# Attention block on eight cores: five tiles in the first block, softmax transposed by DMA, attention times v in four quadrants

## What was changed

- The first block holds five tiles instead of four (`R = 5` buffers of xnT, qT and v; kT only 3), with new orders for all engines; the gate's products now come first.
- Eight staging slots instead of five: two of their own, six laid over the buffers of kT, exp, its transpose, attention and its transpose, and `s_bf`, before those are in use.
- The transpose of the softmax numerators goes from TensorE (`PT`, copied out by ScalarE in `PTe`) to a DMA transpose (`dP`) on SyncE's queue, for tiles 0 to 14; tile 15 keeps `PT`.
- `av` uses all four quadrants of the array. Half of v must then lie on the other partitions: two DMAs per tile (`dv`, 64 KB each) copy it into `v2_sb`. The columns of v's weights are reordered on the host to match.
- For tile 15 the transpose of the attention output is done by TensorE (`aT`, copied by ScalarE in `aTe`) instead of a DMA, its gating by VectorE instead of GpSimd, and its result is stored in two halves.
- In the new order `av` of a steady tile stands five dense products after its `sc`, instead of four and `PT`.

```diff
-R = 4
-NQ = 4
-NS = 5
+R = 5
+RK = 3
+NQ = 5
+NOWN = 2
+NS = NOWN + 6
...
 PE_ORDER (a steady tile)
-sc.9 k0.10 k1.10 PT.9 p0.8 p1.8 av.9 v0.10 v1.10 f0.10 f1.10 q0.11 q1.11
+sc.9 k0.10 k1.10 p0.8 p1.8 v0.10 av.9 v1.10 f0.10 f1.10 q0.11 q1.11
 PE_ORDER (the first and the last of it)
-xnT.0 q0.0 xnT.2 xnT.1 q0.2 q0.1 xnT.3 f0.0 f0.3 q0.3 q1.1
+xnT.1 xnT.0 f0.0 xnT.2 f0.1 f0.2 xnT.4 xnT.3 f0.4 f0.3 q0.0
-v0.15 av.14 v1.15 p0.13 p1.13 f0.15 sc.15 f1.15 p0.14 p1.14 PT.15 av.15 p0.15 p1.15
+f0.15 sc.15 f0.14 f1.15 p1.14 PT.15 f1.14 av.15 p0.14 aT.15 p0.15 p1.15
 SP_ORDER (its beginning, and a steady tile)
-stq.7 stq.1 c.0 stq.9 stq.0 stq.2 x.0 stq.3 x.1 x.2 x.3
+x.0 c.0 stf.1 stf.3 stf.2 x.1 x.2 stf.0 stq.0 x.3 stq.1 x.4
-x.14 dx.12 dq.11 dk.11 y.9 da.10
+dq.11 dP.10 dx.12 dk.11 dv.11 y.9 da.10 x.15
...
+                elif name == 'dP':
+                    sync.wait_ge(done_s, max(CS[('ex0', t)], CS[('ex1', t)]))
+                    if t >= 2:
+                        sync.wait_ge(done_t, CT[('av', t - 2)])
+                    sync.dma_start_transpose(out=PT_sb[t % 2][:, :].rearrange("p (c j) -> p c j", j=128),
+                                             in_=E_sb[t % 2][:, :]).then_inc(turned_by_dma[name][t % 4], 16)
+                elif name == 'dv':
+                    if t >= 2:
+                        sync.wait_ge(done_t, CT[('av', t - 2)])
+                    sync.wait_ge(done_s, max(CS[('vE0', t)], CS[('vE1', t)]))
+                    sync.dma_start(out=v2_sb[t % 2][0:64, :], in_=v_sb[t % R][64:128, 0:512]).then_inc(v_swapped[t % 2], 16)
+                    sync.dma_start(out=v2_sb[t % 2][64:128, :], in_=v_sb[t % R][0:64, 512:1024]).then_inc(v_swapped[t % 2], 16)
...
             def e_av(t):
-                tensor.wait_ge(done_s, CS[('PTe', t)])
+                if ('PTe', t) in CS:
+                    tensor.wait_ge(done_s, CS[('PTe', t)])
+                else:
+                    wait_turned(tensor, 'dP', t)
                 tensor.wait_ge(done_s, max(CS[('vE0', t)], CS[('vE1', t)]))
+                tensor.wait_ge(v_swapped[t % 2], 32 * (t // 2 + 1))
                 free_c(('av', t))
                 for c in range(8):
                     for r in range(2):
                         for w in range(2):
...
+                            if r == w:
+                                v = v_sb[t % R][r * 64:(r + 1) * 64, r * 512 + c * 64:r * 512 + c * 64 + 64]
+                            else:
+                                v = v2_sb[t % 2][r * 64:(r + 1) * 64, c * 64:c * 64 + 64]
...
-                                                start=True, stop=True, tile_position=(w * 64, w * 64))
+                                                lhsT=PT_sb[t % 2][r * 64:(r + 1) * 64, f:f + 64], rhs=v,
+                                                start=True, stop=True, tile_position=(r * 64, w * 64))
...
+            def e_aT(t):
+                tensor.wait_ge(done_v, max(CV[('aE0', t)], CV[('aE1', t)]))
+                free_t(('aT', t))
+                for c in range(8):
+                    ins = tensor.transpose(out=P_T[bank_t[('aT', t)]][:, c * 128:(c + 1) * 128],
+                                           in_=a_sb[t % 2][:, c * 128:(c + 1) * 128], identity=eye[:, :])
```

More of the change, by code:

```diff
@@ L24 @@
 NG = 5
-R = 4
-NQ = 4
-NS = 5
+R = 5
[3 more added lines that the diff above has]
+NS = NOWN + 6
+RS = 6
 QK = ('q0', 'q1', 'k0', 'k1')
@@ L40 @@
[L40 to L44, removed]
@@ L45 @@
-p1.14 PT.15 av.15 p0.15 p1.15
+xnT.1 xnT.0 f0.0 xnT.2 f0.1 f0.2 xnT.4 xnT.3 f0.4 f0.3 q0.0 q0.1 q0.4 v0.1 v0.3 v0.4 q0.3 v0.0 q0.2 q1.2 q1.0 q1.1
+q1.3 qT.2 v0.2 qT.0 v1.4 v1.3 q1.4 qT.1 v1.0 f1.0 f1.3 qT.4 f1.4 v1.1 f1.2 qT.3 v1.2 f1.1 k0.0 k0.2 k0.4 k0.1 k0.3
+k1.0 k1.3 k1.2 k1.1 kT.0 k1.4 sc.0 xnT.5 kT.3 kT.1 q0.5 sc.1 k0.5 av.0 kT.2 v1.5 sc.2 v0.5 kT.4 av.1 p1.0 sc.3 p0.0
+q1.5 av.2 p1.1 p0.1 sc.4 k1.5 p1.2 av.3 p0.2 f0.5 av.4 f1.5 p0.3 p0.4 p1.4 sc.5 p1.3 k0.6 k1.6 q1.6 v0.6 f0.6 av.5
+f1.6 q0.6 q1.7 q0.7 p1.5 v1.7 k1.7 p0.5 sc.6 v1.6 v0.7 f0.7 f1.7 av.6 k0.7 q0.8 q1.8 p1.6 p0.6 k0.8 sc.7 k1.8 v0.8
@@ new lines @@
+v1.8 f0.8 av.7 f1.8 q0.9 q1.9 sc.8 k0.9 k1.9 p0.7 p1.7 v0.9 v1.9 av.8 f0.9 f1.9 q0.10 q1.10 sc.9 k0.10 k1.10 p0.8 p1.8
+v0.10 av.9 v1.10 f0.10 f1.10 q0.11 q1.11 sc.10 k0.11 k1.11 p0.9 p1.9 v0.11 av.10 v1.11 f0.11 f1.11 q0.12 q1.12 sc.11
+k0.12 k1.12 p0.10 p1.10 v0.12 av.11 v1.12 f0.12 f1.12 q0.13 q1.13 sc.12 k0.13 v0.13 p1.11 f0.13 k1.13 v1.14 av.12
+p0.11 f1.13 q1.14 p0.12 q0.14 sc.13 k1.14 v1.13 k0.14 q0.15 k0.15 av.13 p1.12 q1.15 v0.14 sc.14 k1.15 p1.13 v1.15
+p0.13 av.14 v0.15 f0.15 sc.15 f0.14 f1.15 p1.14 PT.15 f1.14 av.15 p0.14 aT.15 p0.15 p1.15
@@ L55 @@
[L55 to L59, removed]
@@ new lines @@
+xnTe.4 xnTe.3 si0.4 sq0.0 si0.3 lq0.0 sq0.1 eq0.0 sq0.4 lq0.1 eq0.1 lq0.4 eq0.4 vE0.1 vE0.3 vE0.4 sq0.3 lq0.3 vE0.0
+eq0.3 sg.7 sq0.2 sq1.2 lq0.2 eq0.2 sg.5 lq1.2 sq1.0 eq1.2 sq1.1 lq1.0 eq1.0 sq1.3 lq1.1 eq1.1 vE0.2 lq1.3 eq1.3 sg.4
+vE1.4 vE1.3 sq1.4 sg.6 lq1.4 vE1.0 eq1.4 si1.0 si1.3 si1.4 vE1.1 si1.2 vE1.2 si1.1 sk0.0 lk0.0 sk0.2 ek0.0 sk0.4 lk0.2
+ek0.2 sk0.1 lk0.4 ek0.4 lk0.1 sk0.3 ek0.1 lk0.3 sk1.0 ek0.3 sk1.3 lk1.0 lnx.5 ek1.0 rsx.5 lk1.3 sk1.2 ek1.3 sk1.1
+kTe.0 lk1.1 lk1.2 ek1.1 sk1.4 ek1.2 xnTe.5 ex1.0 ex0.0 kTe.1 kTe.3 lk1.4 sq0.5 ex0.1 ex1.1 ek1.4 lq0.5 sk0.5 eq0.5
@@ new lines @@
+kTe.2 vE1.5 ex0.2 ex1.2 lk0.5 vE0.5 ek0.5 kTe.4 ex1.3 ex0.3 sq1.5 lq1.5 eq1.5 ex0.4 ex1.4 sk1.5 lk1.5 ek1.5 si0.5
+si1.5 lnx.6 rsx.6 ex0.5 ex1.5 sk0.6 lk0.6 sk1.6 ek0.6 sq1.6 lnx.7 lk1.6 rsx.7 ek1.6 lq1.6 vE0.6 eq1.6 si0.6 si1.6
+lnx.8 sq0.6 sq1.7 rsx.8 lq0.6 eq0.6 lq1.7 sq0.7 eq1.7 lq0.7 eq0.7 vE1.7 sk1.7 lk1.7 ek1.7 ex1.6 ex0.6 vE1.6 vE0.7
+si0.7 si1.7 lnx.9 sk0.7 rsx.9 sq0.8 lk0.7 ek0.7 lq0.8 sq1.8 eq0.8 lq1.8 eq1.8 sk0.8 ex0.7 ex1.7 lk0.8 sk1.8 ek0.8
+vE0.8 lk1.8 ek1.8 vE1.8 si0.8 si1.8 lnx.10 sq0.9 rsx.10 sq1.9 lq0.9 eq0.9 lq1.9 eq1.9 sk0.9 ex0.8 ex1.8 sk1.9 lk0.9
@@ new lines @@
+ek0.9 lk1.9 ek1.9 vE0.9 vE1.9 si0.9 si1.9 lnx.11 sq0.10 rsx.11 sq1.10 lq0.10 eq0.10 ex0.9 lq1.10 eq1.10 sk0.10 ex1.9
+sk1.10 lk0.10 ek0.10 lk1.10 ek1.10 vE0.10 vE1.10 si0.10 si1.10 lnx.12 sq0.11 rsx.12 sq1.11 lq0.11 eq0.11 ex0.10 lq1.11
+eq1.11 sk0.11 ex1.10 sk1.11 lk0.11 ek0.11 lk1.11 ek1.11 vE0.11 vE1.11 si0.11 si1.11 lnx.13 sq0.12 rsx.13 sq1.12 lq0.12
+eq0.12 ex0.11 lq1.12 eq1.12 sk0.12 ex1.11 sk1.12 lk0.12 ek0.12 lk1.12 ek1.12 vE0.12 vE1.12 si0.12 si1.12 lnx.14 sq0.13
+rsx.14 sq1.13 lq0.13 eq0.13 ex0.12 lq1.13 eq1.13 sk0.13 ex1.12 vE0.13 lk0.13 ek0.13 si0.13 sk1.13 lk1.13 vE1.14 ek1.13
@@ new lines @@
+qTe.0 qTe.2 mq1.3 qTe.1 rq1.4 mq1.4 wr.10 qTe.4 wr.15 wr.11 wr.13 wr.14 rk0.0 wr.12 rk0.2 mk0.0 rk0.4 mk0.2 rk0.1
+mk0.4 rk0.3 mk0.1 bn.5 rk1.0 agg.5 mk0.3 rk1.3 mk1.0 xn.5 mk1.3 rk1.2 rk1.1 qTe.3 mx1.0 mk1.1 mx0.0 mk1.2 sm1.0 sm0.0
+rk1.4 rcp.0 mx0.1 mx1.1 rq0.5 sm0.1 sm1.1 aE1.0 rcp.1 aE0.0 mk1.4 mq0.5 mx0.2 mx1.2 rk0.5 sm0.2 sm1.2 aE1.1 aE0.1
+rcp.2 mk0.5 sb1.0 mx1.3 mx0.3 sb0.0 sm0.3 sm1.3 aE0.2 rq1.5 rcp.3 aE1.2 sb1.1 mq1.5 sb0.1 mx0.4 mx1.4 sm0.4 sm1.4
+rk1.5 rcp.4 qTe.5 aE0.3 mk1.5 aE1.3 sb0.2 sb1.2 aE0.4 aE1.4 kTv.5 bn.6 agg.6 sb0.3 xn.6 sb0.4 sb1.4 mx0.5 mx1.5 sm0.5
@@ new lines @@
+sm1.5 sb1.3 rcp.5 rk0.6 bn.7 mk0.6 rk1.6 agg.7 rq1.6 xn.7 mk1.6 mq1.6 aE0.5 aE1.5 bn.8 agg.8 kTv.6 rq0.6 rq1.7 xn.8
+mq0.6 mq1.7 rq0.7 sb1.5 mq0.7 qTe.6 rk1.7 sb0.5 mx1.6 mx0.6 mk1.7 sm1.6 sm0.6 qTe.7 rcp.6 bn.9 agg.9 aE0.6 aE1.6 rk0.7
+xn.9 rq0.8 mk0.7 rq1.8 mq0.8 sb1.6 mq1.8 sb0.6 kTv.7 mx0.7 mx1.7 rk0.8 sm0.7 sm1.7 rk1.8 mk0.8 qTe.8 mk1.8 rcp.7 bn.10
+aE0.7 aE1.7 agg.10 kTv.8 rq0.9 xn.10 rq1.9 mq0.9 mx0.8 mx1.8 mq1.9 rk0.9 sm0.8 rk1.9 sb0.7 mk0.9 mk1.9 sm1.8 qTe.9
+rcp.8 sb1.7 bn.11 agg.11 kTv.9 aE0.8 aE1.8 rq0.10 mx0.9 rq1.10 mq0.10 mx1.9 mq1.10 rk0.10 xn.11 rk1.10 mk0.10 sb0.8
@@ new lines @@
+mk1.10 sm0.9 sb1.8 sm1.9 qTe.10 rcp.9 bn.12 aE0.9 kTv.10 aE1.9 agg.12 rq0.11 mx0.10 rq1.11 mq0.11 mx1.10 mq1.11 rk0.11
+xn.12 rk1.11 mk0.11 sb0.9 mk1.11 sm0.10 sb1.9 sm1.10 qTe.11 rcp.10 bn.13 aE0.10 kTv.11 aE1.10 agg.13 rq0.12 mx0.11
+rq1.12 mq0.12 mx1.11 mq1.12 rk0.12 xn.13 rk1.12 mk0.12 sb0.10 mk1.12 sm0.11 sb1.10 sm1.11 qTe.12 rcp.11 bn.14 aE0.11
+kTv.12 aE1.11 agg.14 rq0.13 mx0.12 rq1.13 mq0.13 mx1.12 mq1.13 rk0.13 xn.14 sm0.12 mk0.13 sb1.11 sm1.12 qTe.13 rcp.12
+rk1.13 aE0.12 aE1.12 sb0.11 mk1.13 bn.15 agg.15 rq1.14 kTv.13 sb0.12 xn.15 mq1.14 mx0.13 mx1.13 rq0.14 sm0.13 sm1.13
@@ L103 @@
+wm.9 ws.9 wm.10 ws.10 wm.15 ws.15 wm.11 ws.11 wm.13 ws.13 wm.14 ws.14 dp1.13 wm.12 ws.12 gm1.0 ga1.0 gm0.0 ga0.0 gm1.1
+ga1.1 gm0.1 ga0.1 gm0.2 gm1.2 ga0.2 ga1.2 gm0.3 ga0.3 gm0.4 gm1.4 ga0.4 ga1.4 gm1.3 ga1.3 gm1.5 ga1.5 gm0.5 ga0.5
+gm1.6 ga1.6 gm0.6 ga0.6 gm0.7 ga0.7 gm1.7 ga1.7 gm0.8 ga0.8 gm1.8 ga1.8 gm0.9 ga0.9 gm1.9 ga1.9 gm0.10 ga0.10 gm1.10
+ga1.10 gm1.11 ga1.11 gm0.11 ga0.11 gm0.12 ga0.12 gm1.12 ga1.12 gm1.13 ga1.13 gm0.13 ga0.13 gm1.14 ga1.14 gm0.14 ga0.14
 """
 NORM_ORDER = """
-q.1 q.2 q.0 q.3 k.0 k.1 k.3 k.2 q.4 k.4 q.5 k.5 q.6 q.7 k.6 k.7 q.8 k.8 q.9 k.9 q.10 k.10 q.11 k.11 q.12 k.12 q.13
@@ L116 @@
```

(153 more changed lines are left out.)

131 lines of the change are left out of this document (47 added, 84 removed).

## What the kernel has to compute

```python
xn  = layernorm(x)                                   # 16384 x 1024
qkv = xn @ W_qkv                                     # 1024 x 3072, windows of 64 tokens, 16 heads of 64
q, k = layernorm(q, gamma, beta), layernorm(k, gamma, beta)      # over each head's 64
attn = softmax(einsum("bqhd,bkhd->bhqk", q * 0.125, k))          # 64 x 64 per window and head
out  = einsum("bhqk,bkhd->bqhd", attn, v) @ W_proj + b_proj
g    = silu(xn @ sign(W_ffn).T)
return x + out * g
```

## Baseline

| | us |
|---|---|
| median of 3 runs (lowest to highest) | 385.43 (383.73 to 385.50) |
| the profiled execution: its own time | 384.79 |
| the profiled execution: its span, slowest core | 381.5 |
| spans of the eight cores | 375.7 to 381.5 |
| TensorE busy (matmuls), share of the span | 323.8 (85%) |
| VectorE / ScalarE / GpSimd busy | 236.9 / 209.3 / 112.0 |

### Its profile

The page is one execution under the profiler, slowest core; times in us unless marked ns, Lnnn a source line. Parts: engine busy times, 40 slices in busy tenths (PEclk is TensorE's granted clock), DMA queues, the critical chain, the costliest instruction groups (busy, mean ns, idle before and its releaser), DMA issues.

```text
span 381.5 us, 8727 instructions; the slowest of 8 cores (375.7 to 381.5 us)
## 1 busy us (share of the span) xinstructions
PE 323.8 (85%) x2920; PEld 153.3 (40%) x2920; DVE 236.9 (62%) x380; ACT 209.3 (55%) x387; POOL 112.0 (29%) x105
## 2 busy tenths in 40 slices
PE   0028494999999999999999999999999999999732
PEld 0014131545454554444444444444444444444310
DVE  2394316654678666777797768585858594846511
ACT  0037553555687667847467383838393839374700
POOL 0944222275001335042240224040404040401614
PEclk9999698999999999999999999999999999999968
DMA  6996999965602344854673835453657163614131
GB/s 171 236 256 217 210 170 234 221 219 76 146 2 58 68 138 134 190 79 130 149 116 125 126 120 130 90 133 87 135 87 140 29 136 32 126 43 83 57 82 55
DMA packets 63114, 48.04 MB, mean 126 GB/s; under 512 B 55264, under 2 KB 55264, under 8 KB 62560
## 3 DMA queue, kind: packets, MB, share of 16 engines
q1 hardware_dynamic: 62496, 43.30, 48.7%
q0 software_dynamic: 576, 4.19, 6.7%
HBM read 29.92 MB, written 8.39 MB: 100 GB/s over the span
## 4 chain that ended last, share of the span: by engine, by line
PE 69%; DMA 14%; DVE 5%; issue 4%; POOL 3%; SPq 2%; ACT 2%; POOLq 0%; DVEq 0%; ACTq 0%
PE P_A L609 62%; DMA stage<-wqkv 9%; PE P_C L658 2%; DMA at_sb<-a_sb 2%; PE P_T L645 2%; DMA gb_sb<-gb 2%; POOL s_bf L324 2%; DVE qkn L368 1%; PE P_C L634 1%; POOL wqkv_sb L315 1%; DVE sumsq L357 1%; DMA xnT<-xnbf 1%; PE P_T L618 1%; SPq L254 1%; POOL x_sb L330 1%
## 5 line engine op out<-in xcount | busy, mean ns | idle before, releaser
L609 PE MATMUL P_A<-wqkv_sb,xnT 128*128 128x512 bf16 x768 | 178.3, 384 | 9.9 <-DVE qkn L368 6.4
L609 PEld LDWEIGHTS P_A<-wqkv_sb,xnT 128*128 128x128 bf16 x768 | 72.7, 99 | 96.1 <-issue 16.1
L324 POOL TENSOR_TENSOR s_bf<-s_bf,g_sb 128x512 bf16<-128x512 bf16 x32 | 37.3, 1167 | 207.3 <-DVE s_bf L422 207.3
L357 DVE TENSOR_REDUCE sumsq<-sq_sb 128x8 f32<-128x512 f32 x64 | 42.6, 679 | 49.9 <-ACT sq_sb L472 49.7
L609 PE MATMUL P_A<-wproj_sb,at_sb 128*128 128x512 bf16 x256 | 60.3, 389 | 7.5 <-DMA at_sb<-a_sb 7.1
L609 PE MATMUL P_A<-wfs_sb,xnT 128*128 128x512 bf16 x256 | 61.7, 392 | 5.0 <-ACT rstd L483 5.0
L368 DVE TENSOR_TENSOR qkn<-P_A,rstd 128x512 bf16<-128x512 f32 x64 | 42.7, 683 | 9.5 <-ACT rstd L483 8.7
L472 ACT ACTIVATE sq_sb<-P_A 128x512 f32<-128x512 f32 x64 | 37.6, 593 | 19.9 <-PE P_A L609 19.5
L490 ACT CAST v_sb<-P_A 128x512 bf16<-128x512 f32 x32 | 18.7, 584 | 41.7 <-PE P_A L609 41.6
L609 PEld LDWEIGHTS P_A<-wproj_sb,at_sb 128*128 128x128 bf16 x256 | 24.7, 100 | 37.9 <-issue 11.2
L609 PEld LDWEIGHTS P_A<-wfs_sb,xnT 128*128 128x128 bf16 x256 | 25.0, 101 | 35.3 <-issue 8.7
(11 more groups left out here) (37 smaller groups left out, 242.7 us busy)
## 6 DMA issues: line engine op xcount, KB each, us to landing
stage<-wqkv SPq DMA_DIRECT2D x16, 512.0 KB, 8.4
x_sb<-x SPq DMA_DIRECT2D x16, 512.0 KB, 4.7
y<-x_sb SPq DMA_DIRECT2D x16, 512.0 KB, 2.8
stage<-wffnT SPq DMA_DIRECT2D x8, 512.0 KB, 13.1
...
at_sb<-a_sb SPq DMA_TRANSPOSE x16, 3.1
```

The lines of the kernel that those rows point to most:

```text
L324: ins = gpsimd.tensor_tensor(out=s_bf[t % 2][:, c], in0=s_bf[t % 2][:, c], in1=g_sb[t % NG][:, c], op=ALU.mult)
L357: return vector.tensor_reduce(out=sumsq[t % 4][:, i * 8:(i + 1) * 8], in_=sq_sb[slot_sq[(g, t)]][:, :].rearrange("p (h d) -> p h d", d=64) ...
L609: ins = tensor.matmul(out=P_A[bank_a[(n, t)]][:, :], lhsT=src[:, k * 128:(k + 1) * 128], rhs=w[:, k * 512:(k + 1) * 512], start=(k == 0), ...
```

## Measured

Change in run time: -7.3%.

The changed kernel takes 356.35 us (median of 4 runs, 356.15 to 357.94) against 384.74 us before (median of 4 runs): 28.4 us less, a ratio of 0.927 (95% interval 0.923 to 0.931). The profiled execution's own time is 357.94 us, its span 356.3 us on core 3; the eight cores take 351.0 to 356.3 us. TensorE is busy for 308.8 us of the span (323.8 before), VectorE 235.3, ScalarE 193.5, GpSimd 108.4.

The account below looks back on a forecast made before the run. The prediction took TensorE alone to bound the steady part; 10 us there, 6 at the start and 5 at the end sum to 21 us, so 385.4 becomes 364 us, with a range of 353 to 378.

Parts of the forecast that it names:

- 10 us in the steady part: Steady tiles, bounded by TensorE: 14 us of work leave it, an estimated 4 us come back as waits, 10 us stay.
- 6 at the start: Start, where TensorE waits 25.9 us for the first normalized tiles: earlier work and a fifth tile save an estimated 6 us.
- 5 at the end: End, where the projection waits 7.1 us for DMA transposes: TensorE transposing the last tile and saved gate work gain 5 us.
- 10 for the softmax transposes: Steady part: the softmax transpose, 0.69 us a tile, leaves TensorE for tiles 0 to 14, about 10 us.
- 4 for the four quadrants: Attention times v falls from 0.69 to 0.45 us in four quadrants, 0.24 us for 16 tiles or 4 us.
- the deduction of 4 us: Steady part: estimated loss to waits, as the DMA transpose must fit tightly within about 9 us on SyncE's crowded queue.
- the strongest way to the other side: Attention waits some 1.6 us per tile for SyncE's queue, 24 us over 15 tiles, start and end gain nothing: 395 us; slower 0.09.
- an earlier first product: Start: activations come first and the gate's weights need no mean, so TensorE's work begins earlier; part of the 6 us.
- the fifth tile's work while weights arrive: Start: a fifth tile gives TensorE more work while weights arrive; part of the 6 us.

## Review

### Why the prediction was right, and where its terms were off

The prediction, 364 us within 353 to 378, had the right direction and held the time, 356.35 us. The measured gain of 28.4 us is larger than the 21 us forecast, which were 10 us in the steady part, 6 at the start and 5 at the end. The first and the last term were too small; the start's was near, as the balance of a larger lead and a loss that the prediction did not name.

**The main cause is that work left TensorE in the part that TensorE bounds.** The prediction counted 14 us for it, 10 for the softmax transposes and 4 for the four quadrants, and gave 4 back for waits. Putting the transposes of tiles 0 to 14 back on TensorE, with nothing else undone, cost 11.0 us (367.37 against 356.35); putting attention times v back into two quadrants cost 4.0 us (360.37). (Between two sets of runs the changed kernel's own time differed by 1.2 us, so such differences hold to a us or so.) That the sum, 15 us, is so near to 14 is partly luck: only 0.44 us a tile, 6.6 of the 11.0 us, was transposing, and most of the rest a wait for the exponentials that the kernel before did not have with its slower transposes of 0.63 us. A reading free of that: from the scores of tile 8 to those of tile 12 the kernel before takes 76.8 us and the changed kernel 73.6, in the mean of the eight cores. That is 0.8 us a tile, and 13 us for 16 tiles, an estimate.

By either figure the deduction of 4 us was too large. The DMA transpose fitted, though it was as tight as the prediction said: five dense products, 9 us, stand between scores and attention times v, and a transpose that landed 3.3 us after its issue was 0.6 us early, while one that took 5.0 us made TensorE wait 1.4 us. All waits for it in the slowest core's trace come to 2.6 us. So the strongest way to the other side, 1.6 us of wait in every tile, did not come: in the steady part of that trace one tile waits.

The Trainium skill, page "VectorE: DVE Perf Modes", section "Rules for kernel authors", advises TensorE for a 128x128 transpose whose result may go to PSUM, and the DMA otherwise. Here the result is needed in SBUF, where ScalarE copies it; done that way for tiles 0 to 14, where TensorE was full and the DMA engines were not (a share of 0.59 with the transposes), it cost the 11.0 us above. For tile 15, whose transpose nothing hides, the trace agrees with it: TensorE and ScalarE's copy make the projection wait 1.41 us, the DMA 3.18 us.

The same skill's page "TensorEngine Tiling (Array Packing)", section "Key Properties", says that different tiles of the array can load weights and multiply in parallel. The trace agrees in direction: 32 products take 0.45 us in four quadrants and 0.69 us in two, not half.

**The end brought more than the 5 us forecast.** From the scores of tile 12 on, the kernel before takes 81.3 us and the changed kernel 70.0, and only some 3 of these 11.3 us are four tiles' share of the steady gain: about 8 us are left for the end, by this estimate. Two things make them. With the last tile's transpose on DMA, its gating on GpSimd and a whole store again, the kernel took 362.22 us, 5.9 us more. The other is the new order of the last tiles, which keeps products of the gate for the gaps: with those moves, the transposes and the quadrants all put back, the stretch still took 75.2 us against 81.3. No run undid that order alone, so its share is read from the traces. The prediction named both but priced them from one row, 7.1 us of waits for the transposed attention output, of which 6.0 were at the end. The new order alone cut those 6.0 us to 3.1, TensorE's transpose to 1.4. And the longer wait costs more than itself: after 3.18 us of it with the moves put back, the 16 matmuls of that projection took 5.30 instead of 3.61 us.

**The start kept 3 to 5 us of a lead of 14, where 6 us were estimated.** The prediction named an earlier first product and the fifth tile's work while weights arrive. The first wait fell only from 25.9 to 23.1 us. The lead is made from 30 to 100 us, where the fifth tile, the earlier gate and the slots give TensorE products to do: 40 dense products instead of 32 by 107 us, some 14 us of work. Most of it was lost again. With the transposes, the quadrants and the moves of the end put back, the kernel took 375.58 us, 9.3 us below the kernel before, but only 3.0 us ahead of it at the scores of tile 8; nearly all the rest of the 9.3 comes from tile 12 on. The changed kernel itself is 11.5 us ahead there, and less eight tiles at 0.8 us that leaves 5 us, an estimate. The loss came between 107 us and there: with all that put back, TensorE waited 4.0 us at the end of the block for the transposed attention output, then ran 24 matmuls in 7.91 instead of 5.34 us, and had three more waits of 1.5 to 1.7 us. Five staging slots instead of eight cost 2.8 us (360.40 against 357.57); the fifth tile was not tried apart from the new orders, so how the rest of the start divides between them is open.

The single undoings add up to 20.9 us, all three together to 19.2 us, so 1.7 us are shared among them; 19.2 us and the 9.3 us that remained make 28.5 us, the measured gain within rounding.
